# Deeper rings of product and low-part buffers, and a top network with batch rows on partitions, in a recommendation kernel on eight cores

## The edit

The ring of products has five slots instead of four, and the low parts three instead of two (the high parts stay at two). The top's weights, its dense input and a third bias are no longer loaded into buffers of their own but, once the last product of tile 2's third layer is made, into the place of tile 2's groups (slot 2 of `x0_spread`) and of the gathered rows. The last tile's third layer is evicted and summed in two halves. The second top layer takes the activations as the stationary operand and 256 weight columns as the moving one, so that batch rows lie on partitions; its bias comes from a matmul with ones; the third layer is a multiply and a sum on VectorE, and two small matmuls and copies turn the result into one row. A kind "A" (low part by an accumulating DMA) is added in the code, but no entry of `KINDS` has it.

```diff
-RING = 4
+RING = 5
 HIGHS = 2
-LOWS = 2
+LOWS = 3
...
-SPLIT_TOP_AT = FIRST_OF[2, 1]
+SPLIT_TOP_LAG = 12
+SPLIT_TOP_AT = LAST_OF[2, 2] + SPLIT_TOP_LAG
...
+        landed = gathered.rearrange("p n d -> p (n d)")
+        wt3_sb = landed[:, 0:TOP2]
+        bias2_sb = landed[0:1, TOP2:2 * TOP2]
+        dense_sb = landed[0:DENSE_ALL, 2 * TOP2:2 * TOP2 + BATCH]
+        h2 = direct[:, 0, 0:TOP2]
+        y_row = direct[0:1, 0, TOP2:TOP2 + BATCH]
+
+        top_place = x0_spread[:, 2, :]
+        wt1_sb = top_place[:, 0:2 * TOP1].rearrange("p (k n) -> p k n", n=TOP1)
+        wt2_sb = top_place[:, 2 * TOP1:4 * TOP1].rearrange("p (k n) -> p k n", n=TOP2)
+        wt1d_sb = top_place[0:DENSE_ALL, 4 * TOP1:5 * TOP1]
+        ones = selecting_sb[0:1, 0:1].to_broadcast([1, BATCH])
...
-        w0b_sb = prod[0:ROWS0, RING - 1, 0:CH0 * SIZE].rearrange("p (c n) -> p c n", n=SIZE)
+        w0b_sb = prod[0:ROWS0, 3, 0:CH0 * SIZE].rearrange("p (c n) -> p c n", n=SIZE)
...
             sp.dma_start(w2_sb[:], w2).then_inc(w2_landed, 16)
-            sp.dma_start(wt1_sb[:], wt1).then_inc(top_landed, 16)
-            sp.dma_start(wt2_sb[:], wt2).then_inc(top_landed, 16)
-            sp.dma_start(wt3_sb[:], wt3).then_inc(top_landed, 16)
+            wait_made(sp, ENTRIES[LAST_OF[2, 2]])
+            sp.dma_start(wt1d_sb, wt1d).then_inc(dense_landed, 16)
+            sp.dma_start(dense_sb, dense_t).then_inc(dense_landed, 16)
+            sp.dma_start(wt1_sb, wt1).then_inc(top_landed, 16)
+            sp.dma_start(wt2_sb, wt2).then_inc(top_landed, 16)
+            sp.dma_start(wt3_sb, wt3.to_broadcast([P, TOP2])).then_inc(top_landed, 16)
+            sp.dma_start(bias2_sb, bias2).then_inc(top_landed, 16)
...
             def top():
-                pe.wait_ge(direct2_summed, TILES)
+
+                h2_bank = half_prod[:, 0:TOP2]
+                pe.wait_ge(half_lo_made, len(IN_HALVES))
+                nc.tensor.matmul(h2_bank, ones, bias2_sb, start=True, stop=False)
+                pe.wait_ge(direct2_summed, TILES + 1)
...
-                    for m in range(TOP2 // P):
-                        mm = nc.tensor.matmul(half_prod[:, m * COLS:m * COLS + BATCH], wt2_sb[:, k, m * P:(m + 1) * P],
-                                              h1[:, k, :], start=(n == 0), stop=(n == TOP1 // P - 1))
-                        if n == TOP1 // P - 1:
-                            mm.then_inc(h2_done, 1)
-                for k in range(TOP2 // P):
-                    pe.wait_ge((h2_act, h2_dve)[k], 1)
-                    mm = nc.tensor.matmul(z[0][0:1, 0:BATCH], wt3_sb[:, k:k + 1], h2[:, k, :],
-                                          start=(k == 0), stop=(k == TOP2 // P - 1))
-                mm.then_inc(y_done, 1)
+                    mm = nc.tensor.matmul(h2_bank, h1[:, k, :], wt2_sb[:, k, :], start=False, stop=(n == TOP1 // P - 1))
+                mm.then_inc(h2_done, 1)
+
+                pe.wait_ge(y_summed, 1)
+                for k in range(2):
+                    rows = slice(k * HALF, (k + 1) * HALF)
+                    nc.tensor.matmul(z[k][0:1, 0:HALF], y[rows, :], selecting_sb[rows, 0:HALF],
+                                     start=True, stop=True).then_inc(y_done[k], 1)
...
+            def sum_last():
+
+                t, half = TILES - 1, cols_of(TILES - 1) // 2
+                for k in range(2):
+                    dve.wait_ge(left_z[2], t + 1 + k)
+                    rows = slice(FIRST_ROW[t] + k * ROWS[t] // 2, FIRST_ROW[t] + (k + 1) * ROWS[t] // 2)
+                    part = direct2[:, t % DIRECTS2, k * half:(k + 1) * half].rearrange("p (b d) -> p b d", d=DIM)
+                    nc.vector.tensor_reduce(pooled[:, 1, rows], part, AX.X, ALU.add).then_inc(direct2_summed, 1)
...
-            dve.wait_ge(h2_done, 2)
-            relu(h2[:, 1, :], half_prod[:, COLS:COLS + BATCH], 3 + TOP1 // P + 1, h2_dve)
+            dve.wait_ge(h2_done, 1)
+            dve.wait_ge(top_landed, 64)
+            dve.wait_ge(direct_summed, TILES)
+            nc.vector.scalar_tensor_tensor(h2[:], half_prod[:, 0:TOP2], 0.0, wt3_sb, ALU.max, ALU.mult).then_inc(h2_weighted, 1)
+            dve.wait_ge(h2_weighted, 1)
+            nc.vector.tensor_reduce(y[:], h2[:], AX.X, ALU.add).then_inc(y_summed, 1)
+            dve.wait_ge(y_done[1], 1)
+            nc.vector.tensor_copy(y_row[:, HALF:BATCH], z[1][0:1, 0:HALF]).then_inc(y_dve, 1)
...
+                    many = 2 if t == TILES - 1 else 1
+                    for k in range(many):
+                        on = slice(k * cols // many, (k + 1) * cols // many)
+                        nc.scalar.activation(direct2[:, t % DIRECTS2, on], zl[:, on], ACT.Relu,
+                                             bias=b).then_inc(left_z[2], 1)
...
-                    act.dma_start(wt1d_sb[:], wt1d).then_inc(dense_landed, 16)
-                    act.dma_start(dense_sb[:], dense_t).then_inc(dense_landed, 16)
```

More of the change, by code:

```diff
@@ L140 @@
 FULLS = [e for e in ENTRIES if kind(e) != "V"]
-SPLITS = [e for e in ENTRIES if kind(e) in "PD"]
+SPLITS = [e for e in ENTRIES if kind(e) in "PDA"]
+BY_DMA = [e for e in ENTRIES if kind(e) == "A"]
 BY_POOL = [e for e in ENTRIES if kind(e) == "P"]
@@ L172 @@
 }
-LOW_LAG = 1
+LOW_LAG = {"P": 1, "D": 1, "A": 2}
 SUM_LAG = 5
@@ L227, in tensor_steps @@
             steps.append(("whole", e, n))
-        elif kind(e) in "PD":
+        elif kind(e) in "PDA":
             steps.append(("high", e, n))
-            late.append((n + LOW_LAG, e))
+            late.append((n + LOW_LAG[kind(e)], e))
         else:
             steps += [("half_high", e, n), ("half_low", e, n)]
-        while late and (late[0][0] <= n or n == len(ENTRIES) - 1 or n == LAST_OF[e[:2]] and late[0][1][:2] == e[:2]):
+        while late and (late[0][0] <= n or n == len(ENTRIES) - 1 or
+                        n == LAST_OF[e[:2]] and any(waiting[:2] == e[:2] for _, waiting in late)):
             steps.append(("low", late.pop(0)[1], n))
@@ L274, with build @@
                for layer in (1, 2)}
-def build(nc, table, ids_bases, selecting, w0a, w0b, w1s, w2, w2s, biases, dense_t, wt1, wt1d, wt2, wt3, out):
+def build(nc, table, ids_bases, selecting, w0a, w0b, w1s, w2, w2s, biases, dense_t, wt1, wt1d, wt2, wt3, bias2, out):
     ctx = ExitStack()
@@ L293, in build @@
         w_lo = [None] + [sb(f"w{layer}_lo", [P, CHUNKS, SIZE], F32R) for layer in (1, 2)]
-        bias_sb = sb("bias_sb", [P, 9])
+        bias_sb = sb("bias_sb", [P, 7])
         selecting_sb = sb("selecting_sb", [P, HALF + WRAPPED])
@@ L300, in build @@
         dense = sb("dense", [DENSE_ALL, BATCH], F32R)
-        dense_sb = sb("dense_sb", [DENSE_ALL, BATCH])
-        wt1d_sb = sb("wt1d_sb", [DENSE_ALL, TOP1])
         wt1d_parts = sb("wt1d_parts", [DENSE_ALL, TOP1], F32R)
-        wt1_sb = sb("wt1_sb", [P, 2, TOP1])
-        wt2_sb = sb("wt2_sb", [P, TOP1 // P, TOP2])
-        wt3_sb = sb("wt3_sb", [P, TOP2 // P])
         ids_sb = sb("ids_sb", [P, 2, FIRST_FETCH[TILES]], I32)
@@ L326, in build @@
         h1 = sb("h1", [P, TOP1 // P, BATCH])
-        h2 = sb("h2", [P, TOP2 // P, BATCH])
-        y = sb("y", [1, BATCH])
+        y = sb("y", [P, 1])
+        landed = gathered.rearrange("p n d -> p (n d)")
[9 more added lines that the diff above has]
+        ones = selecting_sb[0:1, 0:1].to_broadcast([1, BATCH])
         w2_staged = x0_spread[:, 2].rearrange("p (c n) -> p c n", n=SIZE)
-        w0b_sb = prod[0:ROWS0, RING - 1, 0:CH0 * SIZE].rearrange("p (c n) -> p c n", n=SIZE)
+        w0b_sb = prod[0:ROWS0, 3, 0:CH0 * SIZE].rearrange("p (c n) -> p c n", n=SIZE)
         z = [pb(f"z{layer}", [SIZE, COLS]) for layer in range(3)]
@@ L376, in build @@
         lo_made_dve = sem("lo_made_dve")
+        negative_made = sem("negative_made")
+        lo_added = [sem(f"lo_added{slot}") for slot in range(LOWS)]
         high_used = sem("high_used")
@@ L390, in build @@
         h2_done = sem("h2_done")
-        h2_act = sem("h2_act")
-        h2_dve = sem("h2_dve")
-        y_done = sem("y_done")
+        h2_weighted = sem("h2_weighted")
+        y_summed = sem("y_summed")
+        y_done = [sem(f"y_done{k}") for k in range(2)]
+        y_dve = sem("y_dve")
         y_ready = sem("y_ready")
@@ L409, in wait_low @@
                 eng.wait_ge(lo_made_dve, DVE_NO[e] + 1)
+            elif kind(e) == "A":
+                slot = SPLIT_NO[e] % LOWS
+                eng.wait_ge(lo_added[slot], 16 * sum(SPLIT_NO[a] % LOWS == slot for a in BY_DMA[:BY_DMA.index(e) + 1]))
             else:
@@ L517, in _, with add_part @@
             pool.wait_ge(ids_ready, 1)
-            for e in BY_POOL:
+            def add_part(e):
+                n, width = SPLIT_NO[e], len(chunks_of(e)) * cols_of(e[0])
+                pool.wait_ge(negative_made, BY_DMA.index(e) + 1)
+                pool.dma_start(lo[:, n % LOWS, 0:width], prod[:, FULL_NO[e] % RING, 0:width].bitcast(F32R),
+                               accum_op=ALU.add).then_inc(lo_added[n % LOWS], 16)
```

(39 more changed lines are left out.)

## What the kernel has to compute

```python
e = stack([tbl_f[ids[:, f]] for f in range(39)], axis=1)   # (B, 39, 16)
x0 = xk = e
for idx, (W, b) in enumerate(params):                      # three layers, 128 outputs each
    z = einsum('bhd,bkd,hks->bsd', x0, xk, W) + b[None, :, None]
    z = relu(z)
    if idx != 2:
        xk = z[:, :64, :]
        direct.append(z[:, 64:, :])
    else:
        direct.append(z)
z = sum(concatenate(direct, axis=1), axis=-1)              # (B, 256)
h = concatenate([z, dense_ctx], axis=1)                    # (B, 272)
h = maximum(h @ W_top1 + b_top1, 0)                        # (B, 512)
h = maximum(h @ W_top2 + b_top2, 0)                        # (B, 256)
y = h @ W_top3                                             # (B, 1)
```

## The kernel as it stood

| what | value |
|---|---|
| median of 3 runs | 215.84 us |
| profiled execution, its own time | 212.74 us |
| its span on the slowest core (core 1) | 210.4 us |
| PE busy | 183.1 us (87%) |
| PE weight loads busy | 131.8 us (63%) |
| DVE busy | 157.4 us (75%) |
| ACT busy | 86.9 us (41%) |
| POOL busy | 113.6 us (54%) |
| end of the last CIN matmul | 201.46 us |

### Its profile

How to read it: one execution, slowest core, us unless ns; L and a number is a source line. 1 busy time by engine, 2 the same in 40 slices (tenths; PEclk the granted TensorE clock), 3 DMA queues, 4 the chain that set the end, 5 groups by cost and what they waited for, 6 DMA issues and landing times.

```text
span 210.4 us, 2213 instructions; the slowest of 8 cores (203.5 to 210.4 us)
## 1 busy us (share of the span) xinstructions
PE 183.1 (87%) x746; PEld 131.8 (63%) x746; DVE 157.4 (75%) x147; ACT 86.9 (41%) x99; POOL 113.6 (54%) x67
## 2 busy tenths in 40 slices
PE   0963967594879589999999999999999999999966
PEld 0753766483654487555867546586677678688744
DVE  0202529454968999899999999989998999999320
ACT  2500371805020842073146045765553784664021
POOL 4773459776532551053400017779995998995000
PEclk9995799889999969999999999999999999999997
DMA  4433595131075319220006910000000000000000
GB/s 67 121 34 116 139 270 139 11 62 16 5 153 111 71 10 236 26 63 3 0 0 148 255 71 3 3 0 0 0 0 3 0 0 0 0 3 0 0 0 0
DMA packets 9606, 11.26 MB, mean 53 GB/s; under 512 B 6834, under 2 KB 7691, under 8 KB 9084
## 3 DMA queue, kind: packets, MB, share of 16 engines
q1 hardware_dynamic: 7610, 8.05, 16.6%
q10 hardware_dynamic: 706, 2.75, 4.5%
q0 software_dynamic: 1280, 0.33, 2.5%
HBM read 9.79 MB, written 0.29 MB: 48 GB/s over the span
## 4 chain that ended last, share of the span: by engine, by line
PE 71%; DMA 9%; issue 6%; ACT 4%; another core or an unknown queue 4%; DVE 4%; SPq 1%; DVEq 0%
PE z L604 28%; PE z L624 9%; PE z L615 9%; PE z L616 9%; DMA x_spread<-w2s 6%; PE right L569 5%; DMA prod<-w0b 3%; PE z L645 3%; PE z L635 2%; PE z L636 2%; DVE prod L745 2%; PE half_prod L674 2%; ACT hi L873 1%; ACT w_hi L929 1%
## 5 line engine op out<-in xcount | busy, mean ns | idle before, releaser
L513 POOL TENSOR_TENSOR lo<-prod,hi 128x1536 fp32r<-128x1536 f32 (+1 forms) x21 | 66.7, 3191 | 45.6 <-ACT hi L873 43.1
L745 DVE TENSOR_TENSOR prod<-x_spread,right 128x1536 f32<-128x1536 f32 (+1 forms) x53 | 79.8, 1537 | 10.8 <-issue 5.2
L604 PE MATMUL z<-prod,w_sb 128*128 128x512 f32 (+3 forms) x210 | 79.7, 514 | 2.9 <-DVE x_parts L791 1.6
L873 ACT CAST hi<-prod 128x1536 fp32r<-128x1536 f32 (+1 forms) x31 | 41.4, 1340 | 53.1 <-DVE prod L745 46.8
L505 POOL DMA_INDIRECT gathered<-table,idx x40 | 40.1, 1003 | 31.1 <-DMA gathered<-table,idx 22.5
L604 PEld LDWEIGHTS z<-prod,w_sb 128*128 128x128 f32 (+1 forms) x210 | 40.4, 197 | 25.5 <-issue 17.3
L615 PE MATMUL z<-hi,w_lo 128*128 128x512 f32 (+1 forms) x104 | 36.8, 365 | 3.3 <-ACT hi L873 2.4
L616 PE MATMUL z<-hi,w_hi 128*128 128x512 f32 (+1 forms) x104 | 36.1, 359 | 0.0
L569 PE MATMUL right<-x_parts,select 128*128 128x512 f32 (+3 forms) x75 | 28.8, 449 | 5.3 <-DVE prod L745 5.3
L624 PE MATMUL z<-lo,w_hi 128*128 128x512 f32 (+1 forms) x104 | 29.7, 404 | 0.0
L615 PEld LDWEIGHTS z<-hi,w_lo 128*128 128x128 f32 x104 | 20.8, 200 | 7.5 <-issue 4.7
(11 more groups left out here) (58 smaller groups left out, 113.7 us busy)
## 6 DMA issues: line engine op xcount, KB each, us to landing
x_spread<-x_dram SPq DMA_DIRECT2D x3, 1280.0 KB, 9.4
w_sb<-w1s ACTq DMA_DIRECT2D x2, 640.0 KB, 4.3
x_spread<-w2s ACTq DMA_DIRECT2D x1, 1280.0 KB, 11.8
wt_sb<-wt SPq DMA_DIRECT2D x2, 512.0 KB, 10.2
x_left<-x_rows SPq DMA_DIRECT2D x3, 234.0 KB
gathered<-table,idx POOLq DMA_INDIRECT x40, 5.0
x_rows<-gathered SPq DMA_DIRECT2D x40, 8.0 KB
x_spread<-x_dram SPq DMA_DIRECT2D x1, 640.0 KB, 11.3
```

What stands on the lines that cost most here:

```text
L513: nc.gpsimd.tensor_tensor(lo[:, n % LOWS, 0:width], prod[:, FULL_NO[e] % RING, 0:width], hi[:, n % HIGHS, 0:width], ALU.subtract).then_inc ...
L604: mm = nc.tensor.matmul(bank(t, layer), w, prod[0:rows, FULL_NO[e] % RING, k * cols:(k + 1) * cols], **flags(step, k == 0, c == chunks[-1]))
L745: nc.vector.tensor_tensor(shaped(prod[0:rows, n % RING, 0:width], e), left, r, ALU.mult).then_inc(made, 1)
L873: nc.scalar.copy(hi[:, n % HIGHS, 0:width], prod[:, FULL_NO[e] % RING, 0:width]).then_inc(hi_made, 1)
```

## Forecast, written ahead of the run

TensorE was taken to set the pace from about 75 us, so only its start into the dense stretch and the tail count. 1.5 + 0.3 + 0.6 - 0.3 = 2.1 us gained off some 211.5: 209.5 us, range 205.5 to 214.

## Measured

New time over old: 1.011, so slower.

The changed kernel took 212.98 us (median of 22 runs, 211.13 to 216.13) against 211.48 us of the kernel before (22 runs, with the first three, whose median was 215.84 us). The ratio is 1.011, with a 95% interval of 1.0071 to 1.0148: 1.5 to 3.1 us slower. The medians are of all runs, but the ratio leaves out disturbed ones, in which one half of the cores ran over 1% longer at a lower granted clock or which took over 1.5% more than the kernel's fastest (such as one of 235.67 us before).

What follows compares the result with a forecast made beforehand.

Steps and rivals of the forecast that it cites:

- the later loads of the top's weights: Loads for the top layers, with the third low slot: claimed to touch nothing seen on the chain, 0 to 0.3 us.
- Its work there is the same in both kernels: Dense stretch, 100 to 125 us: TensorE, busy for all 25 us, was claimed to do the same work before and after.
- The fifth slot: Product ring, 10 to 80 us: VectorE runs ahead instead of waiting 2.6 us for TensorE's slots; 1.5 us gained.
- The tail: After the last layer: 0.3 us gained by halves, 0.6 by the second top layer, 0.3 lost in the last layer.
- The halves of the last eviction and sum: Tail, last tile: eviction and sum, 0.70 us each, overlap when done in halves; about 0.3 us gained.
- The new last layer: End of the tail: two VectorE passes, a matmul and two copies, some 1.4 us instead of 1.1; 0.3 us lost.
- the chance of a kept clock: Second top layer: bias matmul may keep TensorE at 2.4 GHz, saving 1.7 us; given a third, 0.6 us.
- The way to the other side: Unchanged step order delays low parts TensorE needs, and the longer final chain shows: about 214 us; slower by over 2%: 0.07.

## Afterwards

### Why the prediction was wrong

It forecast 2 us less, 209.5 us; the kernel became 1.1% slower (1.5 to 3.1 us). The 212.98 us lie inside its range, 205.5 to 214 us, and "within 2%" was its likeliest outcome, but neither was earned: the largest terms of the change were not in its sum.

**Main cause: a subtraction of 16x128 that was moved.** The change splits the dense input into high and low parts near 177 us, where the kernel before did it near 85 us. On VectorE this subtraction had taken 0.27 us; it now took 3.12 to 3.14 us on all eight cores, because GpSimd had begun a subtraction of 3.5 us on SBUF half a microsecond earlier, and it ended 0.15 us after that one. VectorE is busy for nearly all of this stretch (9.9 us of 10), so its products, ScalarE's high parts and GpSimd's low parts all came later, and TensorE ran dry. Two marks that are in every trace show the loss: VectorE's last low part of x, the input of the last tile's third layer, made near 170 us, and ScalarE's eviction of that layer, near 200 us. Between them 29.46 us became 32.30 us, and TensorE, which had waited for nothing there, was idle for 1.07 us; around these waits its matmuls also started farther apart. With the split and its two loads put back early, and the other late loads left late, the stretch fell to 30.18 us, TensorE waited for nothing again, and the time fell to 210.99 us, a ratio of 1.0015 instead of 1.011. One extra subtraction of this kind in the kernel before took 3.15 us, lengthened the stretch by 1.98 us, and the mean span of the eight cores from 206.1 to 207.4 us (the ratio of the slowest cores, 1.0011, did not show it). The delay of 3.8 us (2.87 us of stall and 0.95 us of moved work) costs 2.1; the rest was absorbed, probably because VectorE was ahead of TensorE, but by how much was not measured. The Trainium skill, "SBUF — State Buffer", section "Who interferes with whom", says that a VectorE instruction with two inputs in SBUF contends with a GpSimd instruction that reads SBUF, and that whoever starts second is blocked for the whole instruction. The trace agrees, with 0.15 us between the two ends; VectorE's products, with one factor in PSUM, kept their 1.75 us under the same kind of GpSimd work (one at 188.24 us, while GpSimd was busy from 184.79 to 195.27 us).

**The failed step: "the later loads of the top's weights touch nothing that I see on the chain: 0 to 0.3 us".** The loads themselves cost nothing visible: with them still late and only the split early, TensorE was busy for all 30.18 us. But with them the constant that places the split moved, and this took two VectorE operations into the stretch with the least slack, at a cost of 2.12 us. The prediction did not price them, nor ask what GpSimd does at that moment. Its premise was that, as TensorE sets the pace from 75 us on, only TensorE's start into the dense stretch and the tail can move the end. From 100 to 125 us TensorE was busy for 25 us of 25, but VectorE was for 24, and a delay of VectorE by 3.8 us was enough to make TensorE wait.

**"Its work there is the same in both kernels": the same work took longer.** The fp32r matmuls of 512 columns followed each other every 233 ns instead of 229. Moving the buffers by 64 bytes in the changed kernel with the early split, with no instruction changed, brought 229 back and shortened the last 84 us before the eviction by 0.97 us (0.37 and 0.60). So about 1 us of the loss is the place of the buffers.

**The fifth slot, taken for 1.5 us: only 0.14 us of it is sure.** VectorE's waits for slots before 80 us became fewer, two or three instead of four to six, and fell to 2.6 us in the mean of eight cores, against 3.7 with four product slots and two low slots in the same kernel, and 4.3 in the kernel before. (The 2.6 us that the prediction read there was one core's, the least that any of the eight had.) The sixth low part of x, near 115 us, started no earlier in the two profiles (114.4 and 114.3 us). With the rings put back and all else changed, the ratio was 1.0087, not the 1.018 that a loss of 1.5 us would give, and the mean span 209.1 us instead of 208.3. What the rings surely give is 0.14 us in the dense stretch (54.10 to 53.96 us). The rest of the 0.8 us would lie in the start; it is not shown, as the kernel before and the same with one more subtraction, whose starts are alike, also differ by 0.7 us outside the measured stretches (1.98 us more in them, 1.3 us more in all).

**The tail, forecast 0.6 us shorter: 0.25 us longer.** The halves of the last eviction and sum gave 0.1 us instead of 0.3. The second layer took 2.0 us against 1.8 at the same full clock. The new last layer took 1.5 us against 1.3; this term's loss of 0.3 us was 0.2. The gain of 0.6 us was the chance of a kept clock, read from the one core in eight whose clock fell to half; the other seven had 6.4 us tails already. That hope was priced from a rarity.

**The way to the other side, 214 us,** was that VectorE's earlier products delay the low parts that TensorE waits for, and that the longer chain of VectorE passes at the end shows in full. Its size was near, its mechanism was not: with four and two slots the stretch before the last eviction was as long (32.29 us) as with five and three, and the tail cost 0.25 us.

**Sum:** 2.12 (stall and moved work) + 0.97 (place) + 0.25 (tail) - 0.14 (rings) + 0.12 (unexplained in the last stretch) = 3.3 us, from the sixth low part of x to the end. The ratio gives 1.5 to 3.1 us and the mean span grew by 2.2 us (206.1 to 208.3, from two sets of runs), so about 1 us may be won before 115 us, of which 0.7 us can be the scatter just named; that stays open.

### What to carry to other kernels

When a change moves a small operation of VectorE, ask what GpSimd does at the new place: here a subtraction of 0.27 us, with both inputs in SBUF, waited for the rest of GpSimd's running 3.5 us. Near 85 us, where GpSimd mostly fetched, it was not slowed, and neither were the products, which have one factor in PSUM. And read a tail's duration on all cores before a lost clock on one of them is priced as a gain.

When a program on several cores starts with irregular fetches, compare stretches between two marks rather than whole times, and the mean span of all cores rather than the slowest one's: here the stretches repeat within 0.06 us on eight cores, while the start spreads by 6 us and hid 2 us from the ratio.

### What was not expected of the hardware

- The place of buffers in SBUF changes the pace of the same matmuls by 2% (229 to 233 ns for 512 columns). A shift of 64 bytes removed it in one kernel and did not bring it about in another. Which buffers matter, and by what rule, was not found.
- In the tail TensorE's granted clock fell on one of eight cores in the profile of the kernel before (0.58, then 0.50, so mostly 1.2 GHz, while the second layer took 3.52 us instead of 1.8), and on one of eight in the same kernel with the buffers shifted; in the 32 tails of the new form that were seen it fell on none. That is too few to say that the bias matmul in the gap prevents it.
